# Pairwise field products on one core: VectorE and GpSimd as loops over two tiles, and operands copied out of the load slots

## What was changed

VectorE and GpSimd run the first two tiles unrolled, and the other fourteen as a loop of seven passes over two tiles each. So that the waits between steps have the same constants in every pass, these count on two semaphores for each engine (one for each product buffer), and the next unit takes the count back before its third step; only the last step of each of the two chains of a unit counts for SyncE and ScalarE, with two counts a unit instead of seventeen. So that the addresses repeat too, both engines read from a tensor of two sets: ScalarE copies each loaded tile there, 4096 elements in each of 128 partitions, ahead of the two copies of the even half, and GpSimd waits for that copy. The load slots are eight instead of ten and are freed by those copies, the loads are cut into six instead of seven, and the small first copy of ScalarE now stands behind the first load instead of behind the first four. The stores and the arithmetic of the steps are unchanged.

```diff
-SLOTS = 10
+SLOTS = 8
 BUFFERS = 2
-DOUBLED = 2
+SETS = 2
 GROUP = 8
 PAD = 8
-DOUBLED_PAD = 32
+TWICE_PAD = 32
 FIRST_GROUPS = (2, 6, 8, 8, 8)
-LOADS = ((0, 1), (1, 4), (4, 7), (7, 10), (10, 11), (11, 14), (14, 16))
+LOADS = ((0, 1, None), (1, 4, None), (4, 8, None), (8, 9, 0), (9, 12, 3), (12, 16, 7))
...
-    steps, last = [], {}
+    steps, last, followed = [], {}, 0
     for n in range(max(len(chain) for chain in chains)):
         for which, chain in enumerate(chains):
             if n < len(chain):
-                steps.append((*chain[n], last.get(which)))
-                last[which] = len(steps) - 1
-    return steps
+                steps.append((*chain[n], last.get(which), n + 1 < len(chain)))
+                if n + 1 < len(chain):
+                    followed += 1
+                    last[which] = followed
+    return steps, followed, len(chains)
...
     plan = [(f, f + GROUP) for f in range(0, F, GROUP)]
     assert first_plan[-1][1] == F
     UNITS, FIRST_UNITS = len(plan), len(first_plan)
-    upper = interleaved((0, D // 2 + 1), (D // 2 + 1, D))
-    lower = interleaved((D, D + D // 2 + 1), (D + D // 2 + 1, ROWS))
+    LOOPS = (TILES - SETS) // SETS
+    assert LOOPS * SETS + SETS == TILES and SETS * UNITS % BUFFERS == 0
+    upper, UPPER_FOLLOWED, UPPER_LAST = interleaved((0, D // 2 + 1), (D // 2 + 1, D))
+    lower, LOWER_FOLLOWED, LOWER_LAST = interleaved((D, D + D // 2 + 1), (D + D // 2 + 1, ROWS))
...
+        x_slots = ctx.enter_context(nc.sbuf_tensor("x_slots", [P, SLOTS * F * H], F32))
+        even_odd = ctx.enter_context(nc.sbuf_tensor("even_odd", [P, SETS, STRIDE], F32))
+        even_twice = ctx.enter_context(nc.psum_tensor("even_twice", [P, SETS, TWICE_STRIDE], F32))
...
+        upper_step = [ctx.enter_context(nc.semaphore(f"upper_step{s}")) for s in range(BUFFERS)]
+        lower_step = [ctx.enter_context(nc.semaphore(f"lower_step{s}")) for s in range(BUFFERS)]
...
             def load(n):
-                t0, t1 = LOADS[n]
-                at = slot_of(t0) * STRIDE
-                act.dma_start(even_odd[:, at:at + (t1 - t0) * STRIDE],
-                              x_tiles[:, t0 * STRIDE:t1 * STRIDE]).then_inc(x_loaded[n], 16)
-            def double(t):
-                at = slot_of(t) * STRIDE
-                fields = even_odd[:, at:at + STRIDE].rearrange("p (f two d) -> p f two d", two=2, d=D)
+                t0, t1, _ = LOADS[n]
+                at = t0 % SLOTS * F * H
+                act.dma_start(x_slots[:, at:at + (t1 - t0) * F * H],
+                              x_tiles[:, t0 * F * H:t1 * F * H]).then_inc(x_loaded[n], 16)
+            def spread(t):
+                slot = x_slots[:, t % SLOTS * F * H:(t % SLOTS + 1) * F * H]
+                fields = slot.rearrange("p (f two d) -> p f two d", two=2, d=D)
                 even = fields[:, :, 0, :]
-                twice = even_twice[:, t % DOUBLED, 0:F * W].rearrange("p (f w) -> p f w", w=W)
+                twice = even_twice[:, t % SETS, 0:F * W].rearrange("p (f w) -> p f w", w=W)
+                nc.scalar.copy(even_odd[:, t % SETS, 0:F * H], slot).then_inc(x_copied, 1)
                 nc.scalar.copy(twice[:, :, 0:D - 1], even[:, :, 1:D]).then_inc(even_doubled, 1)
                 nc.scalar.copy(twice[:, :, D - 1:W], even).then_inc(even_doubled, 1)
-            for n, (t0, _) in enumerate(LOADS):
-                if t0 < SLOTS:
+            load(0)
+            act.wait_ge(sbuf_pads_set, 1)
+            nc.scalar.copy(warm[:, :], even_odd[:, 0, F * H:F * H + PAD]).then_inc(act_warm, 1)
+            for n in range(1, len(LOADS)):
+                if LOADS[n][2] is None:
                     load(n)
-            act.wait_ge(sbuf_pads_set, 1)
-            nc.scalar.copy(warm[:, :], even_odd[:, SLOTS * STRIDE:SLOTS * STRIDE + PAD]).then_inc(act_warm, 1)
-            act.wait_ge(psum_pads_set, DOUBLED)
+            act.wait_ge(psum_pads_set, SETS)
             for t in range(TILES):
                 act.wait_ge(x_loaded[load_of(t)], 16)
-                if t >= DOUBLED:
-                    act.wait_ge(upper_computed, len(upper) * first_unit(t - DOUBLED + 1))
-                double(t)
-                for n, (t0, t1) in enumerate(LOADS):
-                    if t0 >= SLOTS and t1 - 1 - SLOTS == t - DOUBLED:
-                        act.wait_ge(lower_computed, len(lower) * first_unit(t - DOUBLED + 1))
+                if t >= SETS:
+                    act.wait_ge(upper_computed, UPPER_LAST * first_unit(t - SETS + 1))
+                    act.wait_ge(lower_computed, LOWER_LAST * first_unit(t - SETS + 1))
+                spread(t)
+                for n, (_, _, after) in enumerate(LOADS):
+                    if after == t:
+                        act.wait_ge(x_copied, t + 1)
+                        act.wait_ge(even_doubled, 2 * (t + 1))
                         load(n)
...
         @block.vector
         def _(dve):
             def multiply(t, fields, buffer, i, m):
-                k, slot = fields[1] - fields[0], slot_of(t)
-                first = bass.AP(even_twice, (t % DOUBLED) * DOUBLED_STRIDE + fields[0] * W + i,
-                                [[DOUBLED * DOUBLED_STRIDE, P], [W, k], [1, m], [1, ROWS - i]])
-                second = bass.AP(even_odd, slot * STRIDE + i * H + i + 1,
-                                 [[SLOTS * STRIDE + PAD, P], [0, k], [H + 1, m], [1, ROWS - i]])
+                k, s = fields[1] - fields[0], t % SETS
+                first = bass.AP(even_twice, s * TWICE_STRIDE + fields[0] * W + i,
+                                [[SETS * TWICE_STRIDE, P], [W, k], [1, m], [1, ROWS - i]])
+                second = bass.AP(even_odd, s * STRIDE + i * H + i + 1,
+                                 [[SETS * STRIDE, P], [0, k], [H + 1, m], [1, ROWS - i]])
                 return nc.vector.tensor_tensor(place(buffer, k, i, m), first, second, MULT)
-            for s in range(DOUBLED):
-                nc.vector.memset(even_twice[:, s, F * W:F * W + DOUBLED_PAD], 0.0).then_inc(psum_pads_set, 1)
-            dve.wait_ge(psum_pads_set, DOUBLED)
-            for t in range(TILES):
+            def unit(t, fields, c):
+                step, step_before = upper_step[c % BUFFERS], upper_step[(c - 1) % BUFFERS]
+                for n, (i, m, follows, followed) in enumerate(upper):
+                    if n == UPPER_LAST and c > 0:
+                        dve.wait_ge(step_before, UPPER_FOLLOWED)
+                        dve.sem_inc(step_before, -UPPER_FOLLOWED)
+                    if follows is not None:
+                        dve.wait_ge(step, follows)
+                    multiply(t, fields, c % BUFFERS, i, m).then_inc(step if followed else upper_computed, 1)
+            for s in range(SETS):
+                nc.vector.memset(even_twice[:, s, F * W:F * W + TWICE_PAD], 0.0).then_inc(psum_pads_set, 1)
+            dve.wait_ge(psum_pads_set, SETS)
+            for t in range(SETS):
                 for n, fields in enumerate(first_plan if t == 0 else plan):
                     c = first_unit(t) + n
                     if n == 0:
                         dve.wait_ge(even_doubled, 2 * (t + 1))
+                        dve.wait_ge(x_copied, t + 1)
                     if c >= BUFFERS:
                         dve.wait_ge(unit_stored[c % BUFFERS], 16 * (c // BUFFERS))
-                    for i, m, follows in upper:
-                        if follows is not None:
-                            dve.wait_ge(upper_computed, len(upper) * c + follows + 1)
-                        multiply(t, fields, c % BUFFERS, i, m).then_inc(upper_computed, 1)
+                    unit(t, fields, c)
+            with dve.Fori(0, LOOPS) as it:
+                for t in range(SETS, 2 * SETS):
+                    for n, fields in enumerate(plan):
+                        c = first_unit(t) + n
+                        if n == 0:
+                            dve.wait_ge(even_doubled, 2 * (t + 1) + it * (2 * SETS))
+                            dve.wait_ge(x_copied, t + 1 + it * SETS)
+                        dve.wait_ge(unit_stored[c % BUFFERS],
+                                    16 * (c // BUFFERS) + it * (16 * SETS * UNITS // BUFFERS))
+                        unit(t, fields, c)
...
         @block.gpsimd
         def _(pool):
             def multiply(t, fields, buffer, i, m):
-                k, r, at = fields[1] - fields[0], i - D, slot_of(t) * STRIDE + D
+                k, r, at = fields[1] - fields[0], i - D, (t % SETS) * STRIDE + D
                 first = bass.AP(even_odd, at + fields[0] * H + r + 1,
-                                [[SLOTS * STRIDE + PAD, P], [H, k], [1, m], [1, ROWS - i]])
+                                [[SETS * STRIDE, P], [H, k], [1, m], [1, ROWS - i]])
                 second = bass.AP(even_odd, at + r * H + r + 1,
-                                 [[SLOTS * STRIDE + PAD, P], [0, k], [H + 1, m], [1, ROWS - i]])
+                                 [[SETS * STRIDE, P], [0, k], [H + 1, m], [1, ROWS - i]])
```

(40 more changed lines are left out.)

9 lines of the change are left out of this document (4 added, 5 removed).

## What the kernel has to compute

```python
def reference(r_inputs):                      # (2048, 32, 64)
    x = r_inputs.reshape(-1, 32, 64)
    xt = jnp.transpose(x, (0, 2, 1))          # B, D, F
    had = jnp.einsum('bhd,bmd->bhmd', xt, xt) # products of columns of xt, per d
    had = had.reshape(B, F, D, D)
    iu, ju = jnp.triu_indices(D, k=1)
    return had[:, :, iu, ju].reshape(B, -1)
```

## Where the time went without the edit

| | before |
|---|---|
| median of three runs | 1271.33 us |
| the profiled execution: time | 1270.88 us |
| the profiled execution: span | 1269.0 us |
| VectorE busy | 895.9 us (71%), 1107 instructions |
| GpSimd busy | 731.3 us (58%), 1110 instructions |
| ScalarE busy | 32.4 us (3%), 34 instructions |
| DMA queue of the stores, share of 16 engines | 528.49 MB, 96.4% |
| DMA queue of the loads, share of 16 engines | 16.78 MB, 3.2% |
| the bytes moved | 545.42 MB, mean 430 GB/s |

### One profiled run, no edit

How to read it: one execution, slowest core, us unless ns; L and a number is a source line. 1 busy time by engine, 2 the same in 40 slices (tenths; PEclk the granted TensorE clock), 3 DMA queues, 4 the chain that set the end, 5 groups by cost and what they waited for, 6 DMA issues and landing times.

```text
span 1269.0 us, 2462 instructions
## 1 busy us (share of the span) xinstructions
DVE 895.9 (71%) x1107; ACT 32.4 (3%) x34; POOL 731.3 (58%) x1110
## 2 busy tenths in 40 slices
DVE  5776866866577675776776776876866866866862
ACT  1000000000000000000000000000000000000000
POOL 5664655755466564665665664665665665655651
DMA  9999999999999999999999999999999999999998
GB/s 407 440 416 434 449 428 425 449 425 426 434 431 425 445 431 425 423 433 445 423 433 423 445 433 423 425 449 427 426 423 449 429 423 450 427 425 449 423 427 364
DMA packets 10387, 545.42 MB, mean 430 GB/s; under 512 B 1152, under 2 KB 1152, under 8 KB 1152
## 3 DMA queue, kind: packets, MB, share of 16 engines
q1 hardware_dynamic: 9360, 528.49, 96.4%
q10 hardware_dynamic: 1008, 16.78, 3.2%
HBM read 16.78 MB, written 528.48 MB: 430 GB/s over the span
## 4 chain that ended last, share of the span: by engine, by line
DMA 62%; DVE 36%; ACT 0%; issue 0%; DVEq 0%; ACTq 0%
DMA out_dram<-products 62%; DVE products L143 36%; DMA even_odd<-x_dram 0%; ACT even_twice L113 0%; ACT even_twice L114 0%; DVEq L77 0%; DVEq L152 0%; ACTq L125 0%
## 5 line engine op out<-in xcount | busy, mean ns | idle before, releaser
L143 DVE TENSOR_TENSOR products<-even_twice,even_odd 128x976 f32<-128x976 f32 (+18 forms) x1105 | 895.7, 887 | 347.7 <-DMA out_dram<-products 341.2
L168 POOL TENSOR_TENSOR products<-even_odd 128x112 f32<-128x112 f32 (+17 forms) x1105 | 731.0, 710 | 510.0 <-DMA out_dram<-products 505.4
L113 ACT COPY even_twice<-even_odd 128x992 f32<-128x992 f32 x16 | 15.8, 989 | 1058.4 <-DVE products L143 1051.9
L114 ACT COPY even_twice<-even_odd 128x1024 f32<-128x1024 f32 x16 | 16.1, 1009 | 0.0
L121 ACT ACT_TABLE_LOAD x1 | 1.3, 1283 | 2.7 <-issue 2.7
L146 DVE MEMSET even_twice<- 128x32 f32 x2 | 0.1, 85 | 0.8 <-PEq L214 0.8
L170 POOL MEMSET even_odd<- 128x8 f32 x1 | 0.1, 105 | 0.3 <-POOLq L214 0.3
L214 POOL MEMSET const-float32-0.0<- 128x1 f32 x1 | 0.1, 99 | 0.2 <-issue 0.2
L121 ACT COPY warm<-even_odd 128x8 f32<-128x8 f32 x1 | 0.2, 198 | 0.0
L214 POOL MEMSET const-bfloat16-1.0<- 128x1 bf16 x1 | 0.1, 102 | 0.0
L214 POOL MEMSET const-uint8-127<- 128x1 uint8 x1 | 0.1, 102 | 0.0
## 6 DMA issues: line engine op xcount, KB each, us to landing
out_dram<-products SPq DMA_DIRECT2D x63, 8064.0 KB, 24.1
even_odd<-x_dram ACTq DMA_DIRECT2D x4, 3072.0 KB, 27.8
out_dram<-products SPq DMA_DIRECT2D x1, 6048.0 KB, 25.1
even_odd<-x_dram ACTq DMA_DIRECT2D x2, 1024.0 KB, 15.3
even_odd<-x_dram ACTq DMA_DIRECT2D x1, 2048.0 KB, 29.5
out_dram<-products SPq DMA_DIRECT2D x1, 2016.0 KB, 16.4
```

Of the source, the lines that this page charges most:

```text
L113: nc.scalar.copy(twice[:, :, 0:D - 1], even[:, :, 1:D]).then_inc(even_doubled, 1)
L114: nc.scalar.copy(twice[:, :, D - 1:W], even).then_inc(even_doubled, 1)
L143: return nc.vector.tensor_tensor(place(buffer, k, i, m), first, second, MULT)
L168: return nc.gpsimd.tensor_tensor(place(buffer, k, i, m), first, second, MULT)
```

## On the chip

New time over old: 1.0016, so close to no change.

| | before | after |
|---|---|---|
| median | 1271.39 us (22 executions) | 1273.82 us (22 executions) |
| lowest and highest | 1270.69 to 1275.19 us | 1271.72 to 1275.38 us |
| ratio, with 95% interval | | 1.0016 [1.0010, 1.0022] |
| the profiled execution: time, span | 1270.88, 1269.0 us | 1271.72, 1269.9 us |

The change made the kernel slower by 0.16%, about 2.0 us by the ratio and 2.4 us by the medians. Of the kernel before, 3 of 22 lie above 1273 us.

What follows compares the result with a forecast made beforehand. The prediction took the DMA engines to bound the kernel at 435 GB/s, with the steady part unchanged. Only idle time at the start was added, 1271.3 + 1.2 = 1272.5 us, between 1269.8 and 1275.8 us.

Steps and rivals of the forecast that it cites:

- the forecast's addition of 1.2 us: Whole kernel: only idle DMA time at the start is added, 1271.3 + 1.2 = 1272.5 us; chance of the same 0.62.
- the delay at the start: Start: the first tile's copy makes VectorE begin at about 11.5 instead of 7.43 us, first store at about 15.9.
- The DMA engines bound the kernel, so the loop and the cheaper step waits bring nothing: Steady part: DMA share is 1.00 at 435 GB/s; what loop and semaphores save in a unit only lengthens VectorE's wait.
- The reserve of 5 us in each unit: Each unit: VectorE idles 5.76 us before it, so a loss of up to 5 us only shortens that wait.
- the delay is mostly covered by loads, with 0 to 2 us of idle DMA engines left: Start: nine tiles' loads and the first store occupy the DMA engines to about 28.5 us; they then idle 0 to 2 us.
- The strongest way to slower: Start: the copy's whole 4.1 us shows, as two tiles fewer are loaded ahead: 1275.4 us; chance of slower 0.28.
- nothing is added but the start: Whole kernel: the steady part stays, and only the DMA engines' idle time at the start is added, 1.2 us.

## Afterwards

### Why the prediction came true in its outcome, and which of its steps failed

The forecast was 1272.5 us, between 1269.8 and 1275.8 us, called no change that can be told, for a change that turns two engines into loops and copies every input tile once more. The measured medians are 1271.39 us before and 1273.82 us after, ratio 1.0016 [1.0010, 1.0022]: inside the range and within 0.2%, but a loss that can be told.

**The main cause of the outcome** is that the same bytes keep the 16 DMA engines busy for 99.6% of the span before and after. That the forecast's addition of 1.2 us came close to the measured 2.0 us by the ratio is in part luck: the delay at the start was taken for twice its length, and what loads in the middle of the kernel add was left out.

**The DMA engines bound the kernel, so the loop and the cheaper step waits bring nothing: this held.** The two DMA queues share 16 engines, and their packets fill 96.4% and 3.2% of the span in both kernels. The Trainium skill, page "DMA: Bandwidth & Descriptors", section "Issuing engines are not separate DMA queues", says that transfers run on the same 16 engines whichever engine issued them; by that rule a load from ScalarE takes its time from the stores of SyncE, and the trace agrees, as the two shares sum to 99.6%. VectorE is busy for 895.7 us in both kernels and waits for stores for 341.2 us before and 340.1 after. When VectorE computed the first step of each of its 65 units three times, 155 us more work, the changed kernel with its loop written out became only 5 to 6 us longer. (A unit is 8 fields of 128 rows; its products go out from one of two buffers in a store of 8 MB.) The loop written out alone took 1272.93 us, ratio 1.0007 [0.9999, 1.0016], against 1273.56 us, 1.0013 [1.0004, 1.0021], with the loop: no part of the loop can be told.

**The reserve of 5 us in each unit, the time that VectorE waits for the store that frees its buffer, held in the steady part only.** There the extra work lengthened a unit by 2.5 us and the wait before it fell from about 5.1 to 2.74 us, at hardly any cost. But the fourth unit of the changed kernel waited 1.26 us, where that of the kernel before waited 5.42 us. In the profiled executions the reserve before this unit and the idle DMA time between 40 and 50 us go together:

| kernel | wait before the fourth unit, us | idle DMA time, us |
|---|---|---|
| before | 5.42 | none |
| before, with a copy ahead of the first tile | 2.62 | none |
| changed, first tile without its copy | 2.21 | none |
| changed, one late load of 7 MB | 1.53 | 0.13 |
| changed, loop written out | 1.52 | 0.17 |
| changed | 1.26 | 0.30 |
| changed, repeated | 1.23 | 0.41 |
| changed, two copies at the start | 0.94 | 0.78 |
| before, with eight slots | 0.73 | 1.20 |
| changed, without late loads | 0.28 | 1.38 |
| changed, loop written out, 155 us more work on VectorE | 0 | 2.58 |

A late load is one that is issued in the middle of the kernel, when its slots come free; the others are issued at the start.

**The copy was sized wrong.** It was taken for 4096 elements and 4.1 us; it has 2048 elements and takes 1.90 us. VectorE began at 9.57 and not at 11.5 us, the first store was issued at 13.98 and not at 15.9 us.

**That the delay is mostly covered by loads, with 0 to 2 us of idle DMA engines left, held for that place.** The idle time is 0.30 us. With a second copy of the first tile, which gives the forecast delay (first store at 15.85 us), it is 0.78 us. The strongest way to slower, that the whole delay shows at the start, did not come about there.

**That nothing is added but the start failed.** With the delay of two copies the kernel took 1275.96 us, 4.7 us above the kernel before, and most of the idle time that its trace adds stands after the late load of 4 MB, 1.9 us against 0.78 at the start. The step left out was that loads in the middle of the kernel hold both stores back: after the load of 4 MB VectorE waits 17.64 us for a buffer in that trace, and 14.40 us in that of the changed kernel. How the idle time follows from that is argued and not shown. The two buffers then come back at unequal distances, 20.45 us instead of 19.0 from one unit to the next, but the changed kernel's trace has 20.52 us there and no idle time. Eight slots instead of ten with loads of the new sizes, in the kernel before without any copy, cost 3.4 us (1274.88 us, ratio 1.0030 [1.0020, 1.0040]): 2.2 us of idle DMA time, at the start and after the late load, and 1.4 us of longer store packets. There the late loads come some 150 us later than in the changed kernel, so this shows what the place of loads can cost, and not what the changed kernel's places cost.

**The main cause of the 2 us**, as far as the runs show it, is thus the later start together with the new loads; the loop has no part that could be shown. Without the copy of the first tile the changed kernel took 1271.33 us instead of 1273.56 on the same chip, ratio to the kernel before 1.0000 [0.9992, 1.0009] instead of 1.0013 [1.0004, 1.0021]; the intervals just overlap. With the copy, but with tiles 9 to 15 in one late load of 7 MB, it took 1271.78 us, ratio 1.0002 [0.9993, 1.0011]. Either edit takes the loss away, and both together take no more (1271.45 us). The same copy put into the kernel before, with its ten slots and its own loads, gave 1272.56 us, 1.0004 [0.9995, 1.0012], with 1.4 us more idle DMA time in its trace, after late loads. So neither the copy nor late loads as such are shown to be enough. Nor does leaving the copy out always help: with eight late loads of 1 MB the kernel took 1272.58 us with the copy and 1272.97 us without it, 1.0009 [1.0001, 1.0018] and 1.0010 [1.0001, 1.0019].

**What stays open** is what the upper executions of the changed kernel consist of. They are read as two groups, though only 0.46 us part them, and 21 of 34 lie in the upper one, from 1273.3 us on; without the first copy 2 of 11 do, near 1275 us, with the loop written out 2 of 11, and with one late load of 7 MB none of 11 is above 1272.1 us. The median lies in the upper group, so on this reading most of the 2 us is how often it is met. No trace of such an execution of the changed kernel was recorded. The two kernels whose profiled time lies there (1274.81 us with eight slots in the kernel before, 1274.62 us with two copies) show 1.7 to 2.2 us more idle DMA time than the kernel before, after the late load of 4 MB and at the start; that the changed kernel does the same in its upper executions is argued from them, not shown. Nor is it settled why one load of 7 MB is harmless, though VectorE waits 20.53 us after it, and eight of 1 MB are not. The changed kernel was repeated on one chip only, and the kernels with other late loads ran on two other chips, each against the kernel before on its own; that the share of the upper group differs by chip is not excluded.

### What to carry to other kernels

Where stores through two buffers fill the DMA engines, as here, work saved on the computing engines brought nothing, and work added was nearly free in the steady part as long as it stayed below the wait before each unit (2.5 of 5.1 us were tried). Read that wait for the first units, where it reached zero, and look for idle DMA time after each load, not only in the steady part. A change to the number of load slots or to the place of loads among the stores is a change to the bottleneck, even if the bytes are the same: here such changes were worth up to 3.4 us. Read the size of a copy from the shape of the tile before a duration is scaled to it.

### What was not expected of the hardware

The steady pace is not the same throughout one execution. The chain of the changed kernel, two stretches (start, length, what), with one buffer's stores:

```profile
633.98 24.01 DMA out_dram<-products
...
672.02 24.02 DMA out_dram<-products
...
710.07 24.01 DMA out_dram<-products
```

```profile
1015.50 24.30 DMA out_dram<-products
...
1053.82 24.27 DMA out_dram<-products
...
1092.12 24.29 DMA out_dram<-products
```

A round of two units takes 38.04 us in the first stretch (672.02 - 633.98) and 38.32 us in the second, with the same work. The packets of 64512 bytes took 2.381 us there on average, nearly all 2.380, and 2.389 us here, most of them between 2.380 and 2.401. Over the 32 rounds of the kernel the 0.28 us would come to 9 us, several times what the change cost. Between 550 and 750 us the mean was 2.381 us in the changed kernel, in its repeat, without the first copy and with one load of 7 MB, and 2.385 to 2.386 us in the kernel before, with the loop written out and with two copies at the start. What sets the level was not found out.
